# A gated recurrence: both parts of the state in one pass of the reset and update gates' high weights, with sums added up afterwards

## What was changed

In steps 16 to 111 (the first steps of blocks 2 to the last of block 13) the high weights of the reset and update gates are passed once by the high and the low state together: 16 matmuls of 128 columns in place of 32 of 64. High and low state then sum into two halves of the gate's PSUM bank. Both halves are seeded, each with half of the x part (512 elements in place of 256), and VectorE adds the two halves into the gate's tile, the reset gate in two parts, before ScalarE's sigmoid. The update gate's last four matmuls don't stand within the candidate's any more. The first four matmuls of the step's first x stage go ahead of the candidate's. VectorE's part of `split_slot` moves from behind q_lo to behind the state's update.

```diff
+JOINT = range(16, 112)
+AHEAD_OF_C = 4
...
+            def squash_sums(g, summed, count, halves):
+
+                for n, half in enumerate(halves):
+                    act.wait_ge(summed, count + n + 1)
+                    nc.scalar.activation(gate[g][:, half], gate[g][:, half], ACT.Sigmoid, scale=unscale[:, g:g + 1]).then_inc(gate_ready[g], 1)
...
+                if g in (R, Z) and joint(t):
+                    act.wait_ge(half_seed_scale_ready, 1)
+                    nc.scalar.activation(acc_bank[g][:], added.unsqueeze(1).broadcast_to([P, 2, KC, B]), ACT.Copy,
+                                         scale=half_seed_scale[:, g:g + 1]).then_inc(seed_ready[g], 1)
+                    return
...
-                squash(R, ACT.Sigmoid, t, HALVES)
+                if joint(t):
+                    squash_sums(R, reset_summed, 2 * JOINT.index(t), HALVES)
+                else:
+                    squash(R, ACT.Sigmoid, t, HALVES)
...
-                squash(Z, ACT.Sigmoid, t, WHOLE)
+                if joint(t):
+                    squash_sums(Z, update_summed, JOINT.index(t), WHOLE)
+                else:
+                    squash(Z, ACT.Sigmoid, t, WHOLE)
...
+                if joint(t):
+                    dve.wait_ge(product_done[R], t + 1)
+                    for half in HALVES:
+                        nc.vector.tensor_reduce(flat(gate[R][:, half]), acc_bank[R][:, :, half].rearrange("p n k b -> p (k b) n"), AX_X,
+                                                ALU.add).then_inc(reset_summed, 1)
...
-                for block_m, slot in slots_at(t):
-                    split_slot(block_m, slot)
+                if joint(t):
+                    dve.wait_ge(product_done[Z], t + 1)
+                    nc.vector.tensor_reduce(flat(gate[Z][:]), acc_bank[Z][:].rearrange("p n k b -> p (k b) n"), AX_X, ALU.add).then_inc(update_summed, 1)
+                else:
+                    for block_m, slot in slots_at(t):
+                        split_slot(block_m, slot)
...
+                if joint(t) and s < BLOCK - 1:
+                    for block_m, slot in slots_at(t):
+                        split_slot(block_m, slot)
...
+                    if joint(t) and s == BLOCK - 1:
+                        for block_m, slot in slots_at(t):
+                            split_slot(block_m, slot)
...
+            def rec_both(g, k_of):
+
+                for k in k_of:
+                    for j in range(KC):
+                        mm = nc.tensor.matmul(acc_bank[g][:, :, j, :], wrec_hi[g][:, k, j * P:(j + 1) * P], h_split[:, k],
+                                              start=False, stop=False, skip_group_check=True)
+                return mm
...
                 rec(R, wrec_lo, h_split, LOW, 0)
-                rec(R, wrec_hi, h_split, LOW, 0)
+                if not joint(t):
+                    rec(R, wrec_hi, h_split, LOW, 0)
...
                 rec(Z, wrec_lo, h_split, LOW, 0)
+                if joint(t):
+                    pe.wait_ge(h_lo_ready, 2 * t + 1)
+                    rec_both(R, LOW)
                 pe.wait_ge(h_lo_ready, 2 * t + 2)
...
+                if joint(t):
+                    rec_both(R, HIGH).then_inc(product_done[R], 1)
+                else:
+                    rec(R, wrec_hi, h_split, HIGH, 1).then_inc(product_done[R], 1)
...
+                behind = t < T - 2 and not joint(t)
+                if joint(t):
+                    rec(Z, wrec_lo, h_split, HIGH, 0)
+                    rec_both(Z, range(KC)).then_inc(product_done[Z], 1)
+                    stage(m + 1, (stages_first + stages_last)[0], stop=AHEAD_OF_C)
...
-                    stage(m + 1, n)
+                    stage(m + 1, n, AHEAD_OF_C if joint(t) and n == (stages_first + stages_last)[0] else 0)
```

More of the change, by code:

```diff
@@ L286, in gru_kernel @@
         seed_scale = sb("seed_scale", [P, 4])
+        half_seed_scale = sb("half_seed_scale", [P, 2])
         x_pow2 = sb("x_pow2", [P, 2])
@@ L352, in gru_kernel @@
         q_hi_ready, q_full_ready, q_lo_ready = sem("q_hi_ready"), sem("q_full_ready"), sem("q_lo_ready")
+        half_seed_scale_ready, reset_summed, update_summed = sem("half_seed_scale_ready"), sem("reset_summed"), sem("update_summed")
         keep_ready, new_ready = sem("keep_ready"), sem("new_ready")
@@ L360, in propagates, with joint @@
             return t % CHUNK == CHUNK - 1 and t < T - 1
+        def joint(t):
+            return t in JOINT
         def props_before(t):
@@ L994, in _ @@
                     split_wsum(wsum_gate, wsum_place)
-                for block_m, slot in slots_at(t):
-                    split_slot(block_m, slot)
+                if joint(t):
[4 more added lines that the diff above has]
+                        split_slot(block_m, slot)
                 if t == 1:
                     make_scale(PROP)
+                if t == JOINT[0] - 2:
+                    nc.vector.tensor_scalar(half_seed_scale[:], seed_scale[:, R:Z + 1], 0.5, None, ALU.mult).then_inc(half_seed_scale_ready, 1)
                 dve.wait_ge(gate_ready[Z], t + 1)
@@ L1135, in fill, with bank_of, wait_stage @@
                         mm.then_inc(x_group_summed, 1)
-            def stage(m, n):
+            def bank_of(g, product):
+                return {2: BANK_C, 4: BANK_B, 5: BANK_C}.get(product, BANK_A[g])
+            def wait_stage(m, n):
                 g, product = ORDER[n]
@@ L1154, in stage @@
                 if product == 1:
-                    bank, freed = BANK_A[g], {R: count - 1, Z: count - 3, C: count - 2}[g]
+                    freed = {R: count - 1, Z: count - 3, C: count - 2}[g]
                     if freed > 0:
@@ L1158, in stage @@
                 elif product == 2:
-                    bank = BANK_C
                     if count > 1:
@@ L1162, in stage @@
                 elif product == 3:
-                    bank = BANK_A[g]
                     pe.wait_ge(first_copied, count)
                 elif product == 4:
-                    bank = BANK_B
                     pe.wait_ge(first_copied, count)
                 elif product == 5:
-                    bank = BANK_C
                     pe.wait_ge(c22_begun, 2 * count)
                 elif product == 6:
-                    bank = BANK_A[g]
                     pe.wait_ge(c12_begun, 2 * count)
                 else:
-                    bank = BANK_A[g]
                     pe.wait_ge(c22_out, count)
[L1177 to L1184, removed]
+            def stage(m, n, begin=0, stop=PER_GROUP):
+                g, product = ORDER[n]
+                slot_w, slot_x = FACTORS[product]
+                bank = bank_of(g, product)
+                if begin == 0:
+                    wait_stage(m, n)
+                for i in range(begin, stop):
+                    j, k, part = i // 6, i // 3 % 2, i % 3
+                    weights, values = ((win_hi, x_hi), (win_hi, x_lo), (win_lo, x_hi))[part]
+                    mm = nc.tensor.matmul(in_halves(x_acc[bank][:])[:, j], weights[g][:, slot_w, k, j * P:(j + 1) * P],
+                                          in_halves(values[m % 2][:, slot_x, :])[:, k],
+                                          start=product in (1, 2) and i == 0, stop=False, skip_group_check=True)
+                if stop == PER_GROUP:
+                    mm.then_inc(seven_summed, 1)
             def keep_going(count):
@@ L1282, in _ @@
                 rec(R, wrec_lo, h_split, LOW, 0)
-                rec(R, wrec_hi, h_split, LOW, 0)
+                if not joint(t):
+                    rec(R, wrec_hi, h_split, LOW, 0)
                 pe.wait_ge(h_hi_ready, 2 * t + 2)
                 rec(R, wrec_lo, h_split, HIGH, 0)
-                rec(R, wrec_hi, h_split, HIGH, 0)
-                pe.wait_ge(h_lo_ready, 2 * t + 1)
-                rec(R, wrec_hi, h_split, LOW, 1)
+                if not joint(t):
+                    rec(R, wrec_hi, h_split, HIGH, 0)
+                    pe.wait_ge(h_lo_ready, 2 * t + 1)
+                    rec(R, wrec_hi, h_split, LOW, 1)
                 if t == 0:
@@ L1293, in _ @@
                 rec(Z, wrec_lo, h_split, LOW, 0)
+                if joint(t):
+                    pe.wait_ge(h_lo_ready, 2 * t + 1)
+                    rec_both(R, LOW)
                 pe.wait_ge(h_lo_ready, 2 * t + 2)
[L1295 to L1305, removed]
+                if joint(t):
[7 more added lines that the diff above has]
+                    stage(m + 1, (stages_first + stages_last)[0], stop=AHEAD_OF_C)
+                else:
+                    rec(Z, wrec_hi, h_split, LOW, 0)
+                    rec(Z, wrec_lo, h_split, HIGH, 0)
+                    rec(Z, wrec_hi, h_split, HIGH, 0)
+                    rec(Z, wrec_hi, h_split, LOW, 1)
+                    rec(Z, wrec_hi, h_split, HIGH[:1], 1)
+                    if not behind:
+                        rec(Z, wrec_hi, h_split, HIGH[1:], 1).then_inc(product_done[Z], 1)
                 if t == 1:
@@ L1338, in _ @@
```

(2 more changed lines are left out.)

## The computation

```python
def step(h, inp):
    x_t, prop = inp
    comb = jnp.concatenate([x_t, h], axis=-1)
    z = jax.nn.sigmoid(comb @ Wz + bz)
    r = jax.nn.sigmoid(comb @ Wr + br)
    comb2 = jnp.concatenate([x_t, r * h], axis=-1)
    h_cand = jnp.tanh(comb2 @ Wh + bh)
    h_new = (1.0 - z) * h + z * h_cand
    h_next = jnp.where(prop, jnp.tanh(h_new @ Wp + bp), h_new)
    return (h_next, h_new)
...
return x + ys
```

## Baseline

| | |
|---|---|
| median of 3 runs | 1049.4 us (1048.86 to 1049.57) |
| the profiled execution | 1049.1 us, span 1047.1 us |
| TensorE matmul busy | 1042.3 us, 100% of the span |
| TensorE weight load busy | 965.3 us, 92% |
| VectorE busy | 761.8 us, 73% |
| ScalarE busy | 730.6 us, 70% |
| granted TensorE clock | 1.0 |
| chain that ended last | TensorE 99%: recurrent products 56%, x stages 34% |

### Profiler output for the unedited kernel

One profiled execution on the slowest core, in us unless ns is written; L12 is line 12 of the kernel. 1 busy time (PEld: TensorE's weight loads), 2 busy tenths in 40 slices (PEclk: granted clock), 3 DMA queues, 4 the chain that ended last, 5 costly groups with the idle time before them and its releaser, 6 DMA issues.

```text
span 1047.1 us, 54125 instructions
## 1 busy us (share of the span) xinstructions
PE 1042.3 (100%) x23994; PEld 965.3 (92%) x23994; DVE 761.8 (73%) x2625; ACT 730.6 (70%) x1789; POOL 0.2 (0%) x4
## 2 busy tenths in 40 slices
PE   9999999999999999999999999999999999999998
PEld 4577999999999999999999999999999999999998
DVE  6978888777777676776767767777777776666665
ACT  5877777766766777667676777767776677665665
POOL 0000000000000000000000000000000000000000
PEclk9999999999999999999999999999999999999999
DMA  9312211101111001111001110011110000000001
GB/s 320 118 63 64 83 54 44 43 11 36 44 43 44 24 22 44 43 44 44 22 25 44 43 44 26 21 44 44 44 43 18 29 23 24 23 23 24 23 4 44
DMA packets 38505, 47.63 MB, mean 45 GB/s; under 512 B 2176, under 2 KB 34048, under 8 KB 37888
## 3 DMA queue, kind: packets, MB, share of 16 engines
q1 hardware_dynamic: 38272, 44.19, 12.6%
HBM read 27.40 MB, written 16.78 MB: 42 GB/s over the span
## 4 chain that ended last, share of the span: by engine, by line
PE 99%; DMA 0%; DVE 0%; issue 0%; SPq 0%; ACT 0%; DVEq 0%
PE acc L1266 56%; PE x_acc L1181 34%; PE x_acc L1075 8%; PE x_acc L1201 2%; DMA win_hi<-wr_dram 0%; PE acc L1081 0%; SPq L388 0%; ACT gate L690 0%; DVE new L1013 0%; DVE x_blk L1017 0%; DVEq L175 0%
## 5 line engine op out<-in xcount | busy, mean ns | idle before, releaser
L553 ACT ACTIVATE gate<-acc,unscale 128x128 f32<-128x128 f32 x700 | 237.3, 383 | 235.4 <-PE acc L1266 235.1
L1266 PE MATMUL acc<-h_split,wrec_hi 128*128 128x64 f16 x8192 | 343.5, 193 | 0.0
L1181 PE MATMUL x_acc<-x_hi,win_hi 128*128 128x256 f16 x1092 | 297.7, 273 | 0.0
L1181 PE MATMUL x_acc<-x_hi,win_lo 128*128 128x256 f16 x1092 | 297.6, 273 | 0.0
L1181 PE MATMUL x_acc<-x_lo,win_hi 128*128 128x256 f16 x1092 | 297.6, 273 | 0.0
L1266 PEld LDWEIGHTS acc<-h_split,wrec_hi 128*128 128x128 f16 x8192 | 282.8, 98 | 0.0
L1266 PE MATMUL acc<-q_split,wrec_hi 128*128 128x64 f16 x5088 | 215.2, 193 | 0.0
L1266 PE MATMUL acc<-h_split,wrec_lo 128*128 128x64 f16 x4096 | 203.2, 193 | 0.0
L519 ACT ACTIVATE x_part<-x_acc,bias,part_unscale 128x256 f32<-128x256 f32 x312 | 158.8, 560 | 45.1 <-PE x_acc L1181 45.1
L1266 PEld LDWEIGHTS acc<-q_split,wrec_hi 128*128 128x128 f16 x5088 | 179.0, 98 | 0.0
L579 ACT ACTIVATE acc<-x_part,seed_scale 128x256 f32<-128x256 f32 x383 | 172.9, 478 | 2.1 <-ACT x_part L519 0.4
(11 more groups left out here) (137 smaller groups left out, 1077.5 us busy)
## 6 DMA issues: line engine op xcount, KB each, us to landing
out_dram<-x_blk SPq DMA_DIRECT2D x30, 512.0 KB, 3.3
x_blk<-x_dram SPq DMA_DIRECT2D x24, 512.0 KB, 4.4
x_blk<-x_dram SPq DMA_DIRECT2D x3, 1024.0 KB, 8.9
x_part<-wz_dram SPq DMA_DIRECT2D x4, 256.0 KB, 7.0
x_part<-wh_dram SPq DMA_DIRECT2D x4, 256.0 KB, 6.7
x_part<-wr_dram SPq DMA_DIRECT2D x1, 1024.0 KB, 11.2
x_part<-wz_dram SPq DMA_DIRECT2D x1, 1024.0 KB, 13.4
x_part<-wh_dram SPq DMA_DIRECT2D x1, 1024.0 KB, 15.5
```

Of the source, the lines that this page charges most:

```text
L553: nc.scalar.activation(gate[g][:, half, :], acc[g][:, half, :], func, scale=unscale[:, g:g + 1]).then_inc(gate_ready[g], 1)
L1181: mm = nc.tensor.matmul(in_halves(x_acc[bank][:])[:, j], weights[g][:, slot_w, k, j * P:(j + 1) * P], in_halves(values[m % 2][:, slot_x, : ...
L1266: mm = nc.tensor.matmul(bank[:, j, :], weights[g][:, k, j * P:(j + 1) * P], values[:, k, lo, :], start=False, stop=False, skip_group_check ...
```

## A guess before measuring

The prediction took TensorE to bound the kernel where the change acts. Waits of 1.15 us a block against 0.68 us saved, 12 times, made 5.6 us more: 1054.5 us, between 1043 and 1062, with a 0.61 chance of slower.

## Timing with the edit

New time over old: 1.0204, so slower.

The changed kernel takes 1070.17 us (median of 5 runs, 1069.43 to 1071.15); the kernel before, beside it, 1049.3 us. The ratio is 1.0204, 95% interval 1.0192 to 1.0215. The predicted 1054.5 us had the direction; the range, up to 1062 us, doesn't hold the time.

What follows compares the result with a forecast made beforehand.

Steps and rivals of the forecast that it cites:

- The wide matmuls save 0.085 us in a step, 8.2 us in all: TensorE, gates' matmuls: one of 128 columns takes about 56 ns, replacing two of 29.4; 32 times a step, 96 steps.
- forecast limit of 1041.2 us: Whole kernel: the most the change can reach, with 8.2 us of matmul time saved over 96 steps.
- The sums cost VectorE 1.45 us in a step: VectorE, each step: two reductions of 256 elements at 0.4 us each and one of 512 at 0.65 us.
- The sigmoid behind the update gate's sums: Update gate: its reduction comes behind q_lo; the sigmoid after it leaves VectorE and candidate's tanh waiting about half a microsecond.
- The four x products put ahead of the candidate: Ahead of the candidate on TensorE: 0.44 us covers the reset gate's longer chain only where VectorE is free.
- Behind the third and the sixth step TensorE waits about 0.35 us: Steps with two x stages and a split plus a quarter or sum: VectorE isn't free, TensorE waits about 0.35 us.
- Only those steps: Reset chain: VectorE isn't free when the reset sums end in the third and sixth steps, the only ones named.
- In the fourth step ScalarE's later tanh costs 0.45 us: Fourth step: later tanh and doubled seeds take about 1.1 us against 0.44 us spare; TensorE waits about 0.45 us.
- The sum: Block of eight steps: 1.15 us of waits against 0.68 us saved, 0.47 us more, 12 times, 5.6 us.
- the list of waits: TensorE's waits in a block: about 0.35 us in the third and sixth steps, 0.45 us in the fourth; together 1.15 us.

## Review

### Why the prediction had the direction, but less than a third of the loss

The main cause: VectorE takes its program in order, and the two sets of sums together leave it no slack. It reaches the next step's reset sums about half a microsecond late behind three of a block's eight steps, and one quarter of an x product as late in the eighth, and TensorE waits 2.47 us in every block. With both sums cut to 16 columns and all else kept, the kernel took 1042.75 us in place of 1070.17. With the sums of the reset gate alone it took 1047.15 us, with those of the update gate alone 1045.63 us, both faster than the 1049.1 us of the kernel before beside them.

- **The wide matmuls save 0.085 us in a step, 8.2 us in all: right.** Sixteen of 128 columns take 0.90 us from start to start (525.12 to 526.02 in the trace after), 56 ns each, as forecast from 29.4 ns at 64 columns and 109 ns at 256. The Trainium skill, "TensorE: Matmul & The Clock Gate", section "Wait — 56ns, not 53.3ns?", gives columns over 2.4 GHz plus about 2.5 ns for back-to-back matmuls, 55.6 ns at 128 columns. The trace agrees with that rule. With the sums cut to 16 columns the kernel came within 1.6 us of the forecast limit of 1041.2 us.
- **The sums cost VectorE 1.45 us in a step: right.** Measured: 0.419 twice and 0.685 us, 1.52 us. The Trainium skill, "VectorE: DVE Perf Modes", section "The perf-mode tier table (the rule you actually need)", puts a reduction at the basic rate whatever the type and place of the operand. The trace agrees as far as float32 from PSUM goes: 256 elements more took 266 ns more, 1.04 ns each, as from 32 elements to 256.
- **The sigmoid behind the update gate's sums makes VectorE and the candidate's tanh wait about half a microsecond: right.** VectorE idles 0.58 us there, and the new state begins 0.44 us later than with the sums of either gate alone (5.64 against 5.20 us into a step).
- **The four x products put ahead of the candidate cover the reset gate's longer chain where VectorE is free: right, but what they cost was put at nothing.** They also push the candidate back by 0.44 of the 0.48 us that its first product comes later. With the sums of one gate alone the new state begins 0.40 us later than in the kernel before, with the short sums 0.36 us later. That costs TensorE next to nothing there, but it takes slack that the two sets of sums then lack. No run tried both sums without these products ahead.
- **Behind the third and the sixth step TensorE waits about 0.35 us, as a split and a quarter or sum stand ahead of the reset sums: right in place and mechanism, too small.** It waits 0.51 and 0.53 us. The 0.35 us was worked out from no row. The x products absorb nearly none of VectorE's lateness, since the reset chain itself uses them up, 1.33 us from the start of the sums to the candidate's first matmul: in the second step of a block VectorE began the reset sums 0.58 us later than the 0.2 us that a reduction in time takes to follow the last matmul, and the candidate's first matmul came 0.54 us late. With VectorE's part of the splits cut to a few columns, and the sums whole, the waits behind the third and the sixth step fell to 0.02 and 0.09 us and the kernel took 1058.30 us.
- **Only those steps: wrong, and this is the larger miss.** Behind the first step, too, VectorE is late, and TensorE waits 0.59 us on average. It has no split, so I left it out; but ahead of its x sum it has five tiny operations that make the next block's scale, 0.77 us from the first to what follows them (510.10 to 510.87 in the trace after), more than the 0.66 us from a split to what follows it (525.46 to 526.12). And in the eighth step the last x stage needs a quarter that VectorE ends, and waits 0.49 us for it, because the sums of both gates have delayed the new state ahead of it; with either gate's sums alone this wait is under 0.05 us. I had looked only at waits for the recurrence and not at what else VectorE releases for TensorE.
- **In the fourth step ScalarE's later tanh costs 0.45 us: right in mechanism, mis-sized.** ScalarE's spare time of 0.44 us ahead of the propagation's tanh is gone, and the tanh starts 0.34 us later behind the propagation's products: 0.78 us, where I had put about 1.1 us. TensorE waits 0.18 us. ScalarE is the cause, for the most part: with the splits cut short VectorE idles 0.38 us for the tanh, and 0.14 us of the wait stay. The doubled seeds don't make it by themselves: with them kept and the sums short it is under 0.01 us.
- **The sum:** 1.15 us of waits in a block were forecast, 2.47 us came; less 0.64 us saved that is, to rounding, the 1.82 us measured, 12 times 21.9 us, where 5.6 us were forecast. (The forecast's own sum gives 1055.0 us, not 1054.5.)

The step of the prediction that failed is the list of waits. The three that it named came to 1.22 us, near the forecast 1.15 us only by luck, as the two reset waits were a third too small and ScalarE's was more than twice too large. Two places were missing, behind the first step and at the eighth step's last x stage, 1.08 us together, and smaller waits make up the rest, 0.17 us. The prices of the matmuls and of the sums were right. The direction was not luck: the named waits alone are more than the 0.64 us saved.

### What to carry to other kernels

An engine that is idle a quarter of the time can have no room at all for more work: what counts is the stretch between two hand-overs, in program order, for every step of the pattern, tiny operations included. When an engine that takes its program in order becomes late, look for every wait that it releases, also those outside the chain that was changed. Work that is moved ahead to cover a wait delays what stands behind it; put that into the sum too. Two additions that each pay alone can lose together where they fill the same engine's slack, so try each by itself.

### What the runs showed of the hardware beyond that

A reduction from PSUM of 32 elements a partition took 185 ns, of 256 elements 419 ns, of 512 elements 685 ns: about 0.15 us whatever its size, and 1.04 ns for each further element. VectorE's five operations on one to four columns that make the scale of a block of x, 0.15 to 0.22 us each, start 0.19 us apart for the most part, so together they hold the engine as long as one operation on 512 elements (0.77 us to what follows them, against 0.75 us).
